# One load for both edge sorts, with counting, projection and read-back run beside the two placings

## The chip, the cores and the metric

The kernel runs on 1 core of one Trainium2 chip. The metric is the device time of one execution in microseconds (us); the median of the runs is compared. PE is TensorE, DVE is VectorE, ACT is ScalarE, POOL is GpSimd, SP is SyncE; SPq and POOLq are the issues of DMAs by SP and POOL.

## The reference: what is computed

Four layers of a graph network on 6250 nodes with 256 features and 100000 edges (arrays `src`, `dst`, a relation, a weight). Every layer normalizes the rows, takes the ReLU and adds its result to `x`. Of the first layer, which the change touches, this much matters:

```python
h = jnp.maximum(_layernorm(x, axis=-1), 0.0)
xh = (h @ W).reshape(N, 8, 32)
a_src = jnp.einsum('nhd,hd->nh', xh, att_src)
a_dst = jnp.einsum('nhd,hd->nh', xh, att_dst)
e = jax.nn.leaky_relu(a_src[src] + a_dst[dst], 0.2)
m = jax.ops.segment_max(e, dst)          # softmax over the edges of one dst
...
x = x + batch_norm(segment_sum(alpha * xh[src], dst) + bias) + h
```

Layer 1 is an attention grouped by `src`, layers 2 and 3 sum over `dst`. So the kernel needs the edges ordered by `dst` and by `src`.

## The kernel before, in words

Each order is made by `sort_edges` (L142), called once for `dst` with four words an edge and once for `src` with two. It has three blocks (in a block each engine has its own stream of instructions; a block ends with a barrier of all engines).

1. *Preparation and counting* (L190 to L322). SP loads the key and the other words (L137 to L139) and writes a fill pattern over the slot table in DRAM (L198). The key is split into a high and a low digit, PE turns the digits and words so that an edge stands in a partition, and ACT keeps them. DVE then makes one-hot rows of both digits for 98 groups of 8 x 128 edges (L529 in `one_hot`), and PE sums their products into a 98 x 64 histogram (L298). The histogram goes through DRAM (`bounce`: L200, L202), DVE works out where each node's edges start (L250 to L259), and this goes through DRAM again (L204, L206). A chain behind it makes the table of tiles (`tile_f`, `tile_of`, L262 to L274).
2. *Placing* (L345 to L481), group by group. DVE makes the one-hot rows again; PE turns them (L398), adds up the counts so far (L405, L408), compares the edges of a group (L417), and looks up each edge's place (L432 to L436); DVE reads the index off (L366 to L375); ACT keeps tables (L459 to L463) and stages the words (L465) in a ring of four buffers, which waits until the scatters of four groups before have landed; POOL scatters the words, 8 indirect DMAs of 128 edges a group (L476), 784 in all.
3. *Read-back* (L485 to L509). SP loads the slot table (L488), PE turns it (L498), DVE keeps the words (L506).

The order of the work around it is that of `gnn_kernel` (L1895 on): the load of `x` (`load_nodes`, L612, a block of its own), the sort by `dst`, the sort by `src`, `layer_norm_stats` (L627, DVE: `bn_stats` L645, then a chain up to L661), `attention_scalars` (L677: normalized rows times folded attention weights, 49 node tiles, result stored to DRAM at L699), and `project_and_gather` (L764). In this last one ACT makes the normalized rows (L839 is their store), PE multiplies them with W (L874), DVE adds them to `x` (L926), and then the per-edge scalars are fetched for 104 groups of 8 columns: the first 60 (`pool_groups`) by POOL with indirect DMAs (L830), the other 44 by PE and DVE with one-hot products (L943 to L965), after the projection on those engines. Nothing of this is planned at run time: each engine runs its stream in the order written.

The DMAs that SP issues all go through one queue. `slots_by_dst` has 832 x 128 slots of four words, `slots_by_src` as many of two. The fill tile of L198 is as wide as the slot, so that each partition writes one run of 13312 or 6656 bytes.

Of the kernel before, what the change touches and what calls it, by code (L numbers as in the profile page):

```python
# [23 lines left out]
U = 8  # L24
# [100 lines left out]
def edge_rows(array_dram):  # L125

    full = (KB - 1) * RB * P
    rest = E // P - (KB - 1) * RB
    return (array_dram[0:full].rearrange("(k r e) -> r k e", r=RB, e=P),
            array_dram[full:full + rest * P].rearrange("(r e) -> r e", e=P),  # L130
            array_dram[full + rest * P:E].rearrange("(r e) -> r e", r=1), rest)


def load_edges(sp, tile, array_dram, sem):

    blocks, rows, tail, rest = edge_rows(array_dram)
    sp.dma_start(tile[:, 0:KB - 1, :], blocks).then_inc(sem, 16)  # L137
    sp.dma_start(tile[0:rest, KB - 1, :], rows).then_inc(sem, 16)
    sp.dma_start(tile[rest:rest + 1, KB - 1, 0:E % P], tail).then_inc(sem, 16)  # L139


def sort_edges(nc, c, name, key_dram, fields, words, slots_dram, bounce_dram, out):  # L142

    with ExitStack() as ctx:
        s = Scope(nc, ctx, name)
        key = s.sb("key", [RB, KB, P], I32)
        digit = s.sb("digit", [RB, KB, P], I32)
        digit16 = s.sb("digit16", [RB, 2, KB, P], F16)
        rows = s.sb("rows", [RB, words, KB, P])

        hi = s.sb("hi", [P, EC], F16)
        lo = s.sb("lo", [P, EC], F16)
        iota_hi = s.sb("iota_hi", [P, HI, 2], F16)
        iota_lo = s.sb("iota_lo", [P, LO, 2], F16)
        pay = s.sb("pay", [P, EC, words])
        fill = s.sb("fill", [P, ST, words])
        out.tile_f = s.sb("tile_f", [P, ST])

        hot_hi = s.sb("hot_hi", [P, 4, U // 2, HI, 2], F16)
        hot_lo = s.sb("hot_lo", [P, 4, U // 2, LO, 2], F16)  # L160
        ps = s.psum("ps", [P, 8, 512])
        arrays, convert = fields(s)

        s_load, s_pad, s_fill, s_init = (s.sem(x) for x in ("load", "pad", "fill", "init"))
        s_prep, s_digit, s_words, s_turn, s_kept = (s.sem(x) for x in ("prep", "digit", "words", "turn", "kept"))
        s_hot, s_counted = s.sem("hot"), s.sem("counted")
        s_count, s_bounce, s_start = s.sem("count"), s.sem("bounce"), s.sem("start")
        s_base, s_mm = s.sem("base"), s.sem("base_mm")
        tiles_f = s.sb("tiles_f", [NT, 1])
        tiles_i = s.sb("tiles_i", [NT, 1], I32)  # L170
        total = s.sb("total", [NT, 1])
        base = s.sb("base", [NT, 1])
        first = s.sb("first", [NT, P])
        after = s.sb("after", [NT, P])
        reached = s.sb("reached", [NT, ST])
        iota_t = s.sb("iota_t", [NT, ST], I32)
        iota_tf = s.sb("iota_tf", [NT, ST])
        count98 = s.sb("count98", [HI, LO])
        start98 = s.sb("start98", [HI, LO])
        s_iota = s.sem("iota")  # L180
        hist = ps[0:HI, 7, 0:LO]
        HALF = ST // 2
        packed = s.sb("packed", [1, ST // PACK])
        UNITS = 4 + 2 * words
        halfs = ((0, 4), (4, KB))

        def column(hot, j, u):
            return hot[:, j, u // 2, :, u % 2]

        with nc.Block() as block:  # L190
            @block.sync
            def _(sp):
                sp.wait_ge(s_pad, 1 + len(arrays))
                load_edges(sp, key, key_dram, s_load)
                for tile, array_dram in arrays:
                    load_edges(sp, tile, array_dram, s_load)
                sp.wait_ge(s_fill, 2)
                sp.dma_start(slots_dram.rearrange("(p t) w -> p t w", p=P), fill[:, :, :]).then_inc(s_init, 16)  # L198
                sp.wait_ge(s_count, 1)
                sp.dma_start(bounce_dram[0], count98[:, :]).then_inc(s_bounce, 16)  # L200
                sp.wait_ge(s_bounce, 16)
                sp.dma_start(out.count[:, :], bounce_dram[0].rearrange("(n h) l -> n (h l)", h=2)).then_inc(s_bounce, 16)  # L202
                sp.wait_ge(s_start, 1)
                sp.dma_start(bounce_dram[1].rearrange("(n h) l -> n (h l)", h=2), out.start[:, :]).then_inc(s_bounce, 16)  # L204
                sp.wait_ge(s_bounce, 48)
                sp.dma_start(start98[:, :], bounce_dram[1]).then_inc(s_bounce, 16)  # L206
                sp.wait_ge(s_bounce, 64)
                sp.wait_ge(s_init, 16)

            @block.gpsimd  # L210
            def _(pool):
                pool.memset(key[:, KB - 1, :], NPAD - 1).then_inc(s_pad, 1)
                for tile, _ in arrays:
                    pool.memset(tile[:, KB - 1, :], 0).then_inc(s_pad, 1)
                pool.memset(fill[:, :, 0:words - 1], 0.0).then_inc(s_fill, 1)
                pool.memset(fill[:, :, words - 1:words], -1.0).then_inc(s_fill, 1)
                pool.iota(iota_t[:, :], pattern=[[1, ST]], base=0, channel_multiplier=0).then_inc(s_iota, 1)

            @block.vector
            def _(dve):  # L220
                done = [0]

                def link(ins):

                    done[0] += 1
                    ins.then_inc(s_prep, 1)
                    dve.wait_ge(s_prep, done[0])

                dve.tensor_copy(iota_hi[:, :, :], c.iota[:, 0:HI].unsqueeze(2).to_broadcast([P, HI, 2]))
                dve.tensor_copy(iota_lo[:, :, :], c.iota[:, 0:LO].unsqueeze(2).to_broadcast([P, LO, 2]))  # L230
                dve.wait_ge(s_load, 48 * (1 + len(arrays)))
                link(dve.tensor_scalar(digit[:, :, :], key[:, :, :], LO_BITS, None, ALU.arith_shift_right))
                dve.tensor_copy(digit16[:, 0, :, :], digit[:, :, :]).then_inc(s_digit, 1)
                dve.wait_ge(s_digit, 1)
                link(dve.tensor_scalar(digit[:, :, :], key[:, :, :], LO - 1, None, ALU.bitwise_and))
                dve.tensor_copy(digit16[:, 1, :, :], digit[:, :, :]).then_inc(s_digit, 1)
                convert(dve, rows, s_words)
                dve.tensor_copy(rows[:, words - 1, :, :], key[:, :, :]).then_inc(s_words, 1)
                dve.wait_ge(s_kept, 4)

                def hot(g, j):
                    wait(dve, s_counted, g - 3)
                    one_hot(dve, iota_hi, iota_lo, s_hot, hi, lo, hot_hi, hot_lo, g, j)
# [3 lines left out]
                dve.tensor_copy(count98[:, :], hist).then_inc(s_count, 1)  # L247
                dve.wait_ge(s_bounce, 32)

                link(dve.tensor_reduce(total[:, :], out.count[:, :], AX.X, ALU.add))  # L250
                link(dve.tensor_scalar(tiles_f[:, :], total[:, :], float(P - 1), None, ALU.add))
                link(dve.tensor_copy(tiles_i[:, :], tiles_f[:, :]))
                link(dve.tensor_scalar(tiles_i[:, :], tiles_i[:, :], 7, None, ALU.arith_shift_right))
                dve.tensor_copy(tiles_f[:, :], tiles_i[:, :]).then_inc(s_base, 1)
                link(dve.tensor_tensor_scan(after[:, :], c.ones[0:NT, :], out.count[:, :], 0.0, ALU.mult, ALU.add))
                link(dve.tensor_tensor(first[:, :], after[:, :], out.count[:, :], ALU.subtract))
                dve.wait_ge(s_mm, 1)
                link(dve.tensor_copy(base[:, :], ps[0:NT, 1, 0:1]))
                dve.scalar_tensor_tensor(out=out.start[:, :], in0=base[:, :].to_broadcast([NT, P]), scalar=float(P),  # L259
                                         in1=first[:, :], op0=ALU.mult, op1=ALU.add).then_inc(s_start, 1)  # L260
                dve.wait_ge(s_iota, 1)
                link(dve.tensor_copy(iota_tf[:, :], iota_t[:, :]))  # L262
                dve.tensor_scalar(reached[:, :], iota_tf[:, :], base[:, 0:1], None, ALU.is_ge).then_inc(s_base, 1)
                dve.wait_ge(s_mm, 2)
                for h in range(2):
                    last = dve.tensor_scalar(out.tile_f[:, h * HALF:(h + 1) * HALF], ps[:, 2 + h, 0:HALF], -1.0, None,
                                             ALU.add)
                    link(last)
                nt4 = out.tile_f[0:1, :].rearrange("p (q k) -> p q k", k=PACK)
                link(dve.tensor_copy(packed[:, :], nt4[:, :, PACK - 1]))  # L270
# [323 lines left out]
def started(g, lag):  # L594

    return not (isinstance(g, int) and g < lag)
# [1386 lines left out]
```

## Time and profile before

| what | us |
|---|---|
| median of 3 runs | 9694.98 (9694.97 to 9700.7) |
| the profiled execution | 9702.36 |
| its span, first to last instruction | 9700.6 |
| busy: PE, DVE, ACT, POOL | 6076.4, 4933.9, 1984.5, 5653.7 |

The kernel is a row of stages, so the shares of busy time over the whole span say little; the stages are read from the timeline. Between the first instruction and the end of the first layer's fetch of scalars lie the two sorts. The chain of work that the page follows back from the last instruction reaches only to the last stage.

### The profile page before, as it was taken

Reading aid. Unit: us, or ns where it says so; the run is one execution under the profiler, and the core shown is the slowest. Engines: PE = TensorE matmul, PEld = TensorE weight load, DVE = VectorE, ACT = ScalarE, POOL = GpSimd, SP = SyncE. Lnnn points to the kernel's source line nnn. Section 1 sums busy time; section 2 is a strip of 40 time slices with the busy share of each in tenths; the row PEclk is TensorE's granted clock in tenths of the full one; section 3 lists DMA queues with packets and bytes.
Section 4 is the critical chain, followed back from the end, with each engine's and each line's share of the span. In section 5 each row is a group of like instructions: output and inputs, shape, how many; then the busy total and the mean of one; then the engine's idle time right before and its main releaser. Section 6 shows DMA issues by size and latency. Waiting matters only on the chain. (4 is left out here: it accounts for less than half of the span.)

```text
span 9700.6 us, 143332 instructions
## 1 busy us (share of the span) xinstructions
PE 6076.4 (63%) x29801; PEld 4298.6 (44%) x29801; DVE 4933.9 (51%) x11338; ACT 1984.5 (20%) x4865; POOL 5653.7 (58%) x5849
## 2 busy tenths in 40 slices
PE   5555464554663488884663888869995555545553
PEld 5444353443431355553552665524444444334443
DVE  5333353333895366665783666642225555634444
ACT  1111111111111355542212555412210000100000
POOL 2777547773773577770664777700007777267775
PEclk7666666665996688886986888889996777777776
DMA  1000000000100344440102334423333333333334
GB/s 41 2 2 2 15 1 1 1 1 7 34 7 4 91 106 106 107 101 5 31 3 50 105 105 106 100 100 151 151 151 100 103 103 104 69 115 97 98 98 97
DMA packets 533537, 647.59 MB, mean 67 GB/s; under 512 B 362868, under 2 KB 419226, under 8 KB 526682
## 3 DMA queue, kind: packets, MB, share of 16 engines
q0 software_dynamic: 239680, 441.98, 18.2%
q1 hardware_dynamic: 279546, 190.90, 6.2%
q10 hardware_dynamic: 14112, 12.85, 0.4%
q14 instruction: 171, 1.40, 0.1%
q8 instruction: 28, 0.46, 0.0%
HBM read 470.72 MB, written 164.60 MB: 65 GB/s over the span
## 5 line engine op out<-in xcount | busy, mean ns | idle before, releaser
L1355 POOL DMA_INDIRECT sum_rows<-rows,sum_idx x3328 | 3238.9, 973 | 2294.7 <-DMA sum_idx<-c_by_dst_src_rel 986.8
L1426 PE MATMUL sum_ps<-sum_rows,sum_sel 128*128 128x256 f32 x3328 | 1211.9, 543 | 1051.7 <-DMA sum_rows<-rows,sum_idx 1051.7
L1426 PEld LDWEIGHTS sum_ps<-sum_rows,sum_sel 128*128 128x128 f32 x3328 | 929.1, 286 | 1334.9 <-issue 825.9
L1534 PE MATMUL sum_ps<-sum_rows,sum_sel 128*128 128x264 f32 (+1 forms) x3328 | 1255.5, 508 | 316.5 <-DVE layer_acc L1579 287.9
L1402 DVE TENSOR_TENSOR c_acc<-c_acc,sum_ps 128x256 f32 x1664 | 700.8, 421 | 1156.6 <-PE sum_ps L1426 971.8
L830 POOL DMA_INDIRECT proj_ring<-small,proj_idx x832 | 797.4, 958 | 647.3 <-DMA proj_idx<-c_by_src_dst 272.1
L1534 PEld LDWEIGHTS sum_ps<-sum_rows,sum_sel 128*128 128x128 f32 x3328 | 679.8, 236 | 737.0 <-DVE layer_acc L1579 379.8
L1571 DVE TENSOR_TENSOR sum_rows<-sum_rows 128x256 f32<-128x256 f32 x1664 | 701.2, 422 | 529.2 <-DMA sum_rows<-rows,sum_idx 527.8
L476 POOL DMA_INDIRECT slots_by_dst<-sort_dst_stage,sort_dst_idx x784 | 756.1, 964 | 367.1 <-issue 231.6
L476 POOL DMA_INDIRECT slots_by_src<-sort_src_stage,sort_src_idx x784 | 759.4, 969 | 358.1 <-issue 231.6
L1579 DVE TENSOR_TENSOR layer_acc<-layer_acc,sum_ps 128x264 f32 (+1 forms) x1664 | 709.5, 426 | 279.4 <-issue 172.7
L1828 PE MATMUL proj_ps<-proj_w,proj_h_t 128*128 128x512 f32 x1960 | 851.4, 593 | 0.1
L898 PE MATMUL proj_ps<-layer_att,proj_hot_t 128*128 128x196 f32 (+1 forms) x1664 | 486.9, 448 | 215.6 <-DVE proj_masked L957 140.9
L1828 PEld LDWEIGHTS proj_ps<-proj_w,proj_h_t 128*128 128x128 f32 x1960 | 369.4, 190 | 447.7 <-issue 447.2
L1774 DVE COPY proj_stage<-proj_ps 128x512 f32<-128x512 f32 x245 | 169.5, 692 | 669.2 <-PE proj_ps L1828 669.2
L898 PEld LDWEIGHTS proj_ps<-layer_att,proj_hot_t 128*128 128x128 f32 x1664 | 321.6, 214 | 349.0 <-DVE proj_masked L957 262.8
L1526 PEld LDWEIGHTS sum_ps<-sum_own,sum_sel_t 128*128 128x128 f32 x3328 | 394.2, 194 | 99.0 <-issue 86.8
L1526 PE MATMUL sum_ps<-sum_own,sum_sel_t 128*128 128x16 f32 (+1 forms) x3328 | 408.2, 261 | 23.4 <-ACT sum_sel_t L1490 17.2
L957 DVE TENSOR_TENSOR proj_masked<-proj_ps,proj_hot_hi 128x392 f32<-128x392 f32 x592 | 419.7, 824 | 5.9 <-PE proj_ps L898 5.8
L405 PE MATMUL sort_src_ps<-sort_src_rest,c_ident 98*98 98x512 f16 x98 | 63.9, 652 | 460.4 <-DVE sort_src_rest L355 460.4
L405 PE MATMUL sort_dst_ps<-sort_dst_rest,c_ident 98*98 98x512 f16 x98 | 63.9, 652 | 449.4 <-DVE sort_dst_rest L355 449.4
L355 DVE TENSOR_TENSOR sort_dst_rest<-sort_dst_ps,sort_dst_near 98x64 f16<-98x64 f32 x97 | 21.8, 225 | 579.6 <-ACT sort_dst_near L459 579.5
(347 smaller groups left out, 9444.8 us busy)
## 6 DMA issues: line engine op xcount, KB each, us to landing
rows<-proj_stage SPq DMA_DIRECT2D x49, 2560.0 KB
sum_rows<-rows,sum_idx POOLq DMA_INDIRECT x3328
proj_ring<-small,proj_idx POOLq DMA_INDIRECT x832
slots_by_dst<-sort_dst_stage,sort_dst_idx POOLq DMA_INDIRECT x784, 2.1
slots_by_src<-sort_src_stage,sort_src_idx POOLq DMA_INDIRECT x784, 2.1
rows<-proj_rows ACTq DMA_DIRECT2D x98, 128.0 KB
sum_own<-layer_pair SPq DMA_DIRECT2D x416, 8.0 KB
sum_own<-layer_pair SPq DMA_DIRECT2D x416, 4.0 KB
```

The costliest lines, as they stand in the source:

```text
L476: pool.indirect_dma_start(slots_dram, bass.IndirectOffsetOnAxis(ap=idx[:, j, u:u + 1], axis=0), stage[:, j, u, :], None).then_inc(s_scat[j ...
L830: pool.indirect_dma_start(ring[:, j, u, :], None, small_dram, bass.IndirectOffsetOnAxis(ap=idx[:, j, u:u + 1], axis=0)) \
L898: mm = pe.matmul(to.rearrange("p (t h) -> p t h", h=H), hot_t[:, j % 2, b * B + i, :], c.att[:, :, 0:H], start=True, stop=True)
L957: ins = dve.tensor_tensor(masked[:, t:t + IN_BANK, :, :].rearrange("p u h t -> p u t h"), look[:, b % 2 * 2 + i, 0:IN_BANK * NT * H] .rear ...
L1355: pool.indirect_dma_start(rows[:, j % 2, u, 0:D], None, table_dram, bass.IndirectOffsetOnAxis(ap=idx[:, j, u:u + 1], axis=0)).then_inc(s_g ...
L1402: dve.tensor_tensor(acc, acc, ps[:, u % BANKS, 0:D], ALU.add).then_inc(s_acc, 1)
L1426: pe.matmul(ps[:, u % BANKS, 0:D], sel[:, j % 2, u, :], rows[:, j % 2, u, :], start=True, stop=True).then_inc(s_agg, 1)
L1526: mm = pe.matmul(look[:, u, :], sel_t[:, u, :], own[:, j, u, :], start=True, stop=True)
L1534: pe.matmul(ps[:, BANK0 + u % BANKS, 0:W], sel[:, j, u, :], rows[:, j % 2, u, 0:W], start=True, stop=True).then_inc(s_agg, 1)
L1571: dve.tensor_tensor(r, r, rows[:, j % 2, u, D:W].unsqueeze(2).to_broadcast([P, H, D // H]), ALU.mult).then_inc(s_msg, 1)
L1579: dve.tensor_tensor(acc, acc, ps[:, BANK0 + u % BANKS, 0:W], ALU.add).then_inc(s_acc, 1)
L1828: mm = pe.matmul(ps[:, 2 + m % RING, :], h_t[:, k, half, :], w[:, half, m * 512:(m + 1) * 512], start=half == 0, stop=half == 1)
```

## The change

- `count_edges` takes the place of `load_nodes` and of the first block of the sort by `src`: one block loads `src`, `dst`, relation, weight, `x`, W and the attention vectors, counts the `src` keys, folds the attention weights into 16 columns beside W, and ends with the norm's statistics. Both fill patterns lie in one tile of five words, of which words 0 to 1 and 1 to 4 are stored to the two slot tables, by SP, ahead of the histogram's way through DRAM.
- `place_first` places the `src` order. Beside its first 48 groups it counts the `dst` keys, two groups for each; beside the other groups it projects layer 0, one node tile for each, W and attention columns in one product of 272 columns. `look`, the PSUM tile of the lookups, has one buffer in place of two.
- `place_second` places the `dst` order, and reads the `src` slots back after its first four groups.
- `read_back` reads the `dst` slots back by itself, through two PSUM banks in place of eight.
- In layer 0 `layer_norm_stats`, `attention_scalars` and the projection in `project_and_gather` are gone; `pool_groups` is 52 in place of 60. Layer 1 keeps all of them.

```diff
+def count_edges(nc, c, a, edges, starts, fills, w, w_loads, att_drams, heads, fold):
...
+        fill = s.sb("fill", [P, ST, 5])
...
             def _(sp):
+                sp.wait_ge(s_pad, 4)
+                load_edges(sp, src, a["src"], s_src)
+                load_edges(sp, dst, a["dst"], s_dst)
+                load_edges(sp, rel, a["edge_type_20"], s_rel)
+                load_edges(sp, norm, a["edge_weight1"].rearrange("e w -> (e w)"), s_norm)
+                sp.wait_ge(s_zero, 1)
+                sp.dma_start(c.x[:, 0:NT - 1, :], a["x"][0:(NT - 1) * P, :].rearrange("(t p) d -> p t d", p=P)) \
+                    .then_inc(s_x, 16)
+                sp.dma_start(c.x[0:LAST, NT - 1, :], a["x"][(NT - 1) * P:N, :]).then_inc(s_x, 16)
+                for to, of in w_loads:
+                    sp.dma_start(to, of).then_inc(s_w, 16)
+                for i in range(2):
+                    sp.dma_start(vec[:, i, :], att_drams[i].partition_broadcast(P)).then_inc(s_w, 16)
+                sp.wait_ge(s_fill, 3)
+                sp.dma_start(fills[0].rearrange("(p t) w -> p t w", p=P), fill[:, :, 0:2]).then_inc(s_init, 16)
+                sp.dma_start(fills[1].rearrange("(p t) w -> p t w", p=P), fill[:, :, 1:5]).then_inc(s_init, 16)
+                starts.sp_counts(sp, edges)
+                starts.sp_starts(sp, edges)
+                sp.wait_ge(s_init, 32)
...
             def _(dve):
...
+                edge_groups(dve, hot)
+                dve.wait_ge(s_counted, EG)
+                dve.tensor_copy(edges.count98[:, :], hist).then_inc(starts.s_count, 1)
+                dve.wait_ge(s_w, 16 * (len(w_loads) + 2))
...
+                starts.dve_starts(dve, c, base_ps)
+                dve.wait_ge(s_x, 32)
+                stat.dve_rows(dve, c, st)
+                stat.dve_moments(dve, c, st)
+                starts.dve_relative(dve, edges, 0)
+                stat.dve_scales(dve, c)
...
+class Projecting:
+    def act_step(self, act, n, k):
...
+            act.copy(self.rows[:, k, :], self.product[:, 0:D]).then_inc(self.s_rows, 1)
+            act.copy(c.att[:, bass.ds(m, 1), :].squeeze(1), self.product[:, D:self.W]).then_inc(self.s_att, 1)
...
+            act.copy(self.h_t[:, k, :, :], self.turned.rearrange("p (a b) -> p a b", a=2)).then_inc(self.s_h_t, 1)
...
+            hidden_rows(act, c, self.h, n, k).then_inc(self.s_h, 1)
...
+PROJECT_FROM = 48
+def place_first(nc, c, edges, words, slots_dram, w, heads, table_dram, small_dram, starts):
...
+        def steps(eng, placing, counting, projecting, between):
+            def first(i):
+                for j in range(4):
+                    placing(i * 4 + j, j)
+                    for k in range(2):
+                        counting(i * 8 + 2 * j + k, k)
+            loop(eng, PROJECT_FROM // 4, first)
...
+            def second(i):
+                for j in range(4):
+                    placing(i * 4 + j + PROJECT_FROM, j)
+                    projecting(i * 4 + j, j % 2)
...
+def place_second(nc, c, edges, words, slots_dram, first, first_words, first_slots):
...
             def _(sp):
+                rb.sp_load(sp)
...
             def _(dve):
+                rb.dve_reached(dve)
+                edge_groups(dve, lambda g, j: pl.dve_body(dve, g, j),
+                            after_first=lambda: (rb.dve_tiles(dve), rb.dve_split(dve)))
+                pl.dve_end(dve)
...
+def sort_and_project(nc, c, a, by_src, by_dst, slots_by_src, slots_by_dst, bounce_src, bounce_dst, heads, rows_dram,
+                     small_dram):
...
+        count_edges(nc, c, a, edges, starts[0], (slots_by_src, slots_by_dst), w, w_loads, att, heads, w[:, :, D:])
+        place_first(nc, c, edges, slice(2, 4), slots_by_src, w, heads, rows_dram, small_dram, starts[1])
+        place_second(nc, c, edges, slice(0, 4), slots_by_dst, by_src, 2, slots_by_src)
+    read_back(nc, c, "back_dst", by_dst, 4, slots_by_dst)
...
-        load_nodes(nc, c, a["x"])
-        sort_edges(nc, c, "sort_dst", a["dst"], dst_fields(a["src"], a["edge_type_20"], a["edge_weight1"]), 4,
-                   slots_by_dst, bounce_dst, by_dst)
-        sort_edges(nc, c, "sort_src", a["src"], src_fields(a["dst"]), 2, slots_by_src, bounce_src, by_src)
...
+                    project_and_gather(nc, c, "look0", None, rows, idx, heads, small, gathered, pool_groups=52)
```

## Rows read from the trace of the kernel before

**Rows 1.** Timeline, POOL: first and last scatter of each placing (start, duration, engine, line)

```profile
157.03 1.14 POOL L476 DMA_INDIRECT slots_by_dst<-sort_dst_stage,sort_dst_idx  x1 [128.44 <-DVE sort_dst_idx L375]
...
1150.80 0.96 POOL L476 DMA_INDIRECT slots_by_dst<-sort_dst_stage,sort_dst_idx  x1 [0.30 <-issue]
...
1305.58 0.99 POOL L476 DMA_INDIRECT slots_by_src<-sort_src_stage,sort_src_idx  x1 [119.52 <-DVE sort_src_idx L375]
...
2302.64 0.96 POOL L476 DMA_INDIRECT slots_by_src<-sort_src_stage,sort_src_idx  x1 [0.30 <-issue]
```

**Rows 2.** Timeline, one group in the middle of the `dst` placing

```profile
604.92 0.22 ACT L465 COPY sort_dst_stage<-sort_dst_pay 128x32 f32 x1 [6.25 <-DMA slots_by_dst<-sort_dst_stage,sort_dst_idx]
...
608.59 0.17 DVE L375 TENSOR_SCALAR sort_dst_idx<-sort_dst_pos 128x8 uint32<-128x8 f32 x1
...
609.22 0.42 DVE L529 TENSOR_TENSOR sort_dst_hot_lo<-sort_dst_iota_lo,sort_dst_lo 128x512 f16<-128x512 f16 x1
...
610.61 0.62 PE L398 MATMUL sort_dst_ps<-c_ident,sort_dst_hot_hi 128*98 128x128 f16 x8
...
615.20 0.22 ACT L465 COPY sort_dst_stage<-sort_dst_pay 128x32 f32 x1 [6.00 <-DMA slots_by_dst<-sort_dst_stage,sort_dst_idx]
```

**Rows 3.** Timeline, SP and DVE, from the start to the `dst` placing

```profile
3.35 12.52 SPq L623 DMA_DIRECT2D c_x<-in_x  x1
24.31 0.34 SPq L137 DMA_DIRECT2D sort_dst_key<-in_dst  x1
...
39.37 0.37 SPq L198 DMA_DIRECT2D slots_by_dst<-sort_dst_fill  x1
...
129.23 0.22 DVE L247 COPY sort_dst_count<-sort_dst_ps 98x64 f32<-98x64 f32 x1 [0.96 <-PE sort_dst_ps L298]
...
134.91 0.26 SPq L204 DMA_DIRECT2D bounce_dst<-c_by_dst_start  x1
...
143.34 0.19 DVE L348 TENSOR_SCALAR sort_dst_rel<-sort_dst_start 98x64 f32<-98x64 f32 x1 [0.53 <-PEq L190]
```

**Rows 4.** Timeline, SP, PEld and DVE, from the end of the `dst` placing to the fetch stage

```profile
1162.57 0.31 SPq L488 DMA_DIRECT2D sort_dst_back<-slots_by_dst  x1
1174.93 5.50 PEld L498 LDWEIGHTS sort_dst_ps<-c_ident,sort_dst_back 104*128 104x128 f32 x32 [65.93 <-issue]
...
1292.25 0.20 DVE L348 TENSOR_SCALAR sort_src_rel<-sort_src_start 98x64 f32<-98x64 f32 x1 [0.54 <-PEq L190]
...
2316.12 0.31 SPq L488 DMA_DIRECT2D sort_src_back<-slots_by_src  x1
...
2329.09 16.10 DVE L645 BATCH_NORM_STATS2 ln_stats<-c_x 128x6 f32<-128x256 f32 x49
...
2349.21 0.21 DVE L661 SCALAR_TENSOR_TENSOR c_shift<-ln_mean,c_rstd 128x49 f32<-128x49 f32 x1
...
2423.34 1.86 SPq L814 DMA_DIRECT2D proj_idx<-c_by_dst_src  x3
```

**Rows 5.** Timeline, POOL and DVE, the fetch of the scalars in layer 0

```profile
2954.32 0.95 POOL L830 DMA_INDIRECT proj_ring<-small,proj_idx  x1 [0.30 <-issue]
...
3034.26 0.94 POOL L830 DMA_INDIRECT proj_ring<-small,proj_idx  x1 [0.30 <-issue]
...
2517.41 0.40 DVE L943 TENSOR_TENSOR proj_hot_hi<-proj_iotas,proj_hi 128x392 f16<-128x392 f16 x1
...
2967.42 1.79 DVE L965 TENSOR_REDUCE layer_gathered<-proj_masked 128x32 f32<-128x1568 f32 x1
```

**Rows 6.** DMA view, 2416 to 2422 us (40 slices): layer 0's `small`, runs of 32 bytes

```profile
GB/s 0 0 0 0 0 0 0 15 65 57 55 54 54 54 54 55 54 55 55 55 54 55 54 55 54 55 55 55 54 55 55 51 7 0 0 0 0 0 0 0
```

**Rows 7.** DMA view, 4612 to 4622 us (40 slices): layer 1's `small`, runs of 16 bytes

```profile
GB/s 0 0 0 0 0 20 29 27 27 27 26 20 20 13 11 9 13 10 11 7 5 4 7 4 4 7 7 8 7 9 7 12 7 16 13 11 3 0 0 0
DMA packets 6288, 0.10 MB, mean 10 GB/s; under 512 B 6288, under 2 KB 6288, under 8 KB 6288
```

**Rows 8.** Timeline, PE, first node tiles of the projection in layer 0

```profile
2427.16 2.07 PE L874 MATMUL proj_ps<-project_w,proj_h_t 128*128 128x256 f32 x4 [1.96 <-DVE proj_h_t L923]
```

More of the change, by code:

```diff
@@ L127, in edge_rows, with load_edges @@
+def load_edges(sp, tile, array_dram, sem):
     full = (KB - 1) * RB * P
     rest = E // P - (KB - 1) * RB
[L129 to L139, printed above, removed]
@@ L159, in sort_edges @@
         hot_hi = s.sb("hot_hi", [P, 4, U // 2, HI, 2], F16)
         hot_lo = s.sb("hot_lo", [P, 4, U // 2, LO, 2], F16)
+        vec = s.sb("vec", [P, 2, D])
+        prod = s.sb("prod", [P, 2, 2, D])
         ps = s.psum("ps", [P, 8, 512])
[L162 to L166, printed above, removed]
@@ L178, in sort_edges @@
-        count98 = s.sb("count98", [HI, LO])
-        start98 = s.sb("start98", [HI, LO])
-        s_iota = s.sem("iota")
+        s_dst, s_src, s_rel, s_norm, s_pad = (s.sem(x) for x in ("dst", "src", "rel", "norm", "pad"))
+        s_fill, s_init, s_zero, s_x, s_w = (s.sem(x) for x in ("fill", "init", "zero", "x", "w"))
+        s_digit, s_digit16, s_word, s_turn, s_kept = (s.sem(x) for x in ("digit", "digit16", "word", "turn", "kept"))
+        s_hot, s_counted, s_prod, s_fold = (s.sem(x) for x in ("hot", "counted", "prod", "fold"))
@@ L324, in sort_edges @@
-        assert HI * 2 <= P * 2 and U * LO == 512
-        rel98 = s.sb("rel98", [HI, LO])
-        near = s.sb("near", [HI, 2, LO], F16)
-        rest = s.sb("rest", [HI, 2, LO], F16)
-        sums = s.sb("sums", [HI, 2, U, LO], F16)
-        hot_t = s.sb("hot_t", [HI, 2, U, P], F16)
-        same = s.sb("same", [P, 2, U, P], F16)
-        picked = s.sb("picked", [P, U, LO])
-        pos = s.sb("pos", [P, U])
-        idx = s.sb("idx", [P, 4, U], U32)
-        stage = s.sb("stage", [P, 4, U, words])
@@ L335, in sort_edges @@
-        tr = ps[:, 0, :].bitcast(F16).rearrange("p (u e) -> p u e", u=U)
-        prefix = ps[0:HI, 1, :].rearrange("p (u e) -> p u e", u=U)
-        table = ps[0:HI, 2, 0:LO]
-        eq = ps[:, 3:5, :].rearrange("p b (u e) -> p (b u) e", u=4)
-        look = ps[:, 5:7, :].rearrange("p b (u e) -> p b u e", u=U)
-        s_hot2, s_tr, s_hot_t, s_eq, s_same = (s.sem(x) for x in ("hot2", "tr", "hot_t", "eq", "same"))
-        s_table, s_near, s_rest, s_pre, s_sums = (s.sem(x) for x in ("table", "near", "rest", "pre", "sums"))
@@ L515, in edge_groups, with four @@
+def edge_groups(eng, body, after_first=None):
+    def four(i):
+        for j in range(4):
+            body(i * 4 + j, j)
+    four(0)
+    if after_first is not None:
+        after_first()
+    with eng.Fori(1, EG // 4) as i:
+        four(i)
     for g in range(EG // 4 * 4, EG):
```

927 lines of the change are left out of this document (584 added, 343 removed).

## The prediction

> **What bounds the kernel now.** I read the timeline first, by engine and for the stages that the change touches. In each placing POOL issues its 784 scatters back to back: from the first to the last one 993.8 us pass for `dst` and 997.1 us for `src`, 1.27 us a scatter, 10.15 us a group [rows 1]. One group in the middle shows how far the other engines are from being the bound [rows 2]: ACT stages a group at 604.92, having waited 6.25 us for scatters to land; the index comes at 608.59, DVE's one-hot rows end at 609.64, PE has turned the next group at 611.2, and then all three wait for the landing at 615.2. About 6.3 of 10.3 us are used, so there is room for work that needs no POOL. Around the placings lies the contrary: stages in which POOL has nothing to do and one chain of DVE, PE and small DMAs runs. Until the `dst` placing starts 143.3 us pass [rows 3]; between the `dst` slots' read-back and the start of the `src` placing 129.7; from the `src` read-back to the fetch of the scalars 107.2 [rows 4]. These 380 us are what the change attacks. The fetch stage is shared between POOL and DVE [rows 5]. Last I read the DMA view of two stores with short runs [rows 6, 7], because the change makes the fill into such stores.
>
> **The change part by part**, against the profiled execution (9702.36 us, 1.76 above its span and 7.4 above the median of the runs, a shift that I carry over).
>
> *Load and counting.* Today `x` is loaded alone (3.35 to 24.31), then SP issues four edge arrays in 15.1 us [rows 3]. Now the arrays go first, from about 3.6 us (four small memsets ahead), and `x` follows at 18.7 us. The load of `x` takes 21 us as it does today, W and the vectors about 1 us, so the fills reach the queue at about 40.5 us. Counting starts some 24 us earlier than now, its own length is the same, and it ends near 105 us in place of 129.2.
>
> *The fills.* This is the term that decides. The tile has five words a slot and two or four are stored, so the runs are 8 and 16 bytes, where today a partition is one run of 13312 or 6656 bytes. That is 832 x 128 = 106,496 runs a table, 212,992 in all. The trace has a store of 32-byte runs: 6272 of them in 26 slices of 0.15 us, 3.9 us, or 0.62 ns a run [rows 6]. It also has one of 16-byte runs: 6288 packets (each run is one, with 16 over), in 32 slices of 0.25 us, 8.0 us, or 1.27 ns [rows 7]. The second starts at 27 to 29 GB/s, the same packets a second as the first, then sinks; its last 24 slices average 8.5 GB/s, 1.88 ns a run. So both fills take between 132 us (0.62 ns) and 400 us (1.88 ns). I take 1.27 ns, the mean of the row that has the runs' size and direction, 270 us. The lower end stays open because those 16-byte runs lie 2048 bytes apart for a partition, and the fill's are consecutive; the upper end because the slow part is the later one and the fills are 17 times longer.
>
> A rule speaks against this edit. The Trainium skill ("DMA: Bandwidth & Descriptors", Measured) counts about 10.5 ns for each packet of a small transfer; by that the estimate for both fills would be 2236 us, and the total 11571, far slower. Here the trace differs: 6288 packets in 8.0 us are 1.27 ns each [rows 7], so the sum stays with the row.
>
> *What waits behind them.* The histogram's way through DRAM is issued by SP behind the fills, in the same queue, and DVE cannot go on to the norm's statistics before it returns, as `dve_starts` stands ahead of them. So the exposed chain is: fills, then 5.7 us from histogram to starts [rows 3], then 20.3 us of statistics (2329.09 to 2349.42) [rows 4], then a barrier of 0.7. The first placing begins at 40.5 + 270.5 + 26.7 = 337.7 us, in place of 143.3. Without the fills it would be at about 132.
>
> *First placing.* Counting adds four one-hot rows a group on DVE, 1.8 us (a pair takes 0.9: 608.76 to 609.64 [rows 2]), and 16 small products on PE; the projection adds one node tile: 2.07 us of products at the slow clock [rows 8], transposes, three copies on ACT and an addition on DVE. Cover: the 4 us of each group that everybody but POOL waits. POOL stays the bound, and its gap-free pace is kept. Two costs show: the first index comes about 4 us later, as two counts stand before each of the first groups on PE, and POOL's scatters are a little slower beside a busier DVE (1.269 against 1.273 us between the two placings [rows 1]; 3 us for the whole). Together +7 us; below nothing is excluded, as the same scatters are issued, and +15 is the other end. The 49 row stores go to SP's queue, 10 us apart, and nobody waits for them before the block's end. The single `look` buffer makes a lookup wait for the reading of the group before, which ended 2 us ahead of it.
>
> *Between the placings.* The second preparation and the first read-back, 129.7 us [rows 4], shrink to 2.6 (freeing semaphores twice, and the index ramp and its comparison ahead of the first group). The `src` read-back runs after the first four groups, about 10 us of DVE. It is covered since POOL has its first two groups, 20 us, queued by then; uncovered it would cost up to 10.
>
> *After the second placing.* 107.2 us become the `dst` read-back alone: 12.4 us of loading (1162.57 to 1174.93 [rows 4]), about 9 of turning and copying through two banks, 1 of barrier: 22.6.
>
> *Fetch.* POOL's share falls from 60 groups to 52: the last 64 gathers, 79.9 us, go (2954.32 to 3034.26). DVE's rises from 44 to 52. Its 44 took 451.8 us (2517.41 to 2969.21), 10.27 each, so 52 take 534 us and, as no projection precedes them, end about 5 us after POOL's 52 but within the 9 us that the stage takes to close. Gain 79.9 us [rows 5].
>
> *Sum.* Taken away: 143.3 + 129.7 + 107.2 + 79.9 = 460.1. Put in their place: 337.7 + 7 + 2.6 + 22.6 = 369.9. Gain 90.2 us: 9612.2 for the profiled execution, **9605** for the median.
>
> **The rivals.**
> 1. *Fills at the pace of the 32-byte store.* For: the 16-byte store holds this pace for its first 1.75 us, and consecutive runs may be joined on their way. Against: the sinking. 132 us in place of 270: 9466.
> 2. *Slower: the fills keep the sunken pace.* The exposed place is the wait of the histogram behind them. They decide from 361 us on, 1.69 ns a run, where the gain of all other parts is used up. For: 8.5 GB/s in the last three quarters of [rows 7], and that half the runs have only 8 bytes. Against: the store's runs hit the same stretch from all partitions at once. At 1.88 ns: 9735; at 2.15 ns: 9792. The Trainium skill ("DMA: Bandwidth & Descriptors", Specifications) says that under 512 bytes the DMA engines read, modify and write; the trace agrees for 16 bytes, not for 32, which did not slow down.
> 3. *The fills hide.* If the histogram's DMA overtook them and they landed meanwhile, the placing would start at 132 us: 9399. Against: the block waits for both fills anyway. So this needs fills of under 65 us, below the shortest row.
> 4. *The first placing is no longer bound by POOL.* With PE at its slow clock throughout, a group with a node tile comes to about 11.3 us on the path near, counts, sums, lookup, product, turn; 1.2 us over POOL's 10.15 for 49 groups: 9664. Against: PE's own work adds to 8.7 us, and its next group waits for ACT anyway.
>
> That the change doesn't do what it says is not a case here: the stages are gone from the listing.
>
> **How the numbers follow.** Forecast (1.0 to 1.6 ns a run, 9547 to 9675): 0.33. Rival 1: 0.26. Rival 2 from 1.6 ns on: 0.32, of which 0.06 within 0.2% of no change. Rival 3: 0.04. Rival 4: 0.05, of which 0.01 within 0.2%. A measurement of this kernel can tell about 0.2%, 19 us, from no change. Faster: 0.33 + 0.26 + 0.04 + 0.04 = 0.67; the same 0.07; slower 0.26. The range reaches from 9430 (rival 1 with 36 us to spare for the other terms) to 9790 (2.15 ns); outside lie rival 3 and the fills that are slower still, about 0.16.
>
> **What would show it.** In the profile after: two SP fills with 212,992 short packets between 40 and some 310 us, DVE idle from about 105 us until they end, then 5.7 and 20.3 us of chain. If DVE's histogram copy is followed by `dve_starts` within 10 us, the fill term is wrong. Scatters without gaps, 784 in about 1000 us, in both placings; if gaps show in the second half of the first placing, rival 4 holds. No `src` read-back between the placings; 23 us between second placing and fetch; POOL's and DVE's parts of the fetch ending within 10 us of each other, near 541 us after its start. The prediction is wrong if the fills take under 200 or over 350 us, whatever the rest does.

## The result, and the profile after

The changed kernel is slower: 10098.47 us median against 9697.84 us for the kernel before, run beside it; the ratio is 1.0414, with a 95% interval of 1.0399 to 1.043. The forecast was 9605, with a range up to 9790. The profiled execution has a span of 10101.1 us, 400.5 above that of the kernel before (9700.6).

The timeline of the changed kernel, SP's queue, from the two fills to the histogram's way back (start, duration, engine, line):

```profile
37.47 0.70 SPq L433 DMA_DIRECT2D slots_by_src<-begin_fill  x1
38.21 441.50 SPq L434 DMA_DIRECT2D slots_by_dst<-begin_fill  x1
479.76 338.05 SPq L186 DMA_DIRECT2D bounce_src<-edges_count  x1
827.82 0.28 SPq L188 DMA_DIRECT2D c_by_src_count<-bounce_src  x1
```

The same stretch on DVE:

```profile
145.40 0.23 DVE L481 COPY edges_count<-begin_ps 98x64 f32<-98x64 f32 x1 [1.79 <-PE begin_ps L165]
...
830.26 0.28 DVE L207 TENSOR_REDUCE edges_by_src_total<-c_by_src_count 49x1 f32<-49x128 f32 x1 [682.25 <-DMA c_by_src_count<-bounce_src]
...
832.33 16.09 DVE L551 BATCH_NORM_STATS2 begin_stats<-c_x 128x6 f32<-128x256 f32 x49
...
852.51 0.21 DVE L577 SCALAR_TENSOR_TENSOR c_shift<-begin_mean,c_rstd 128x49 f32<-128x49 f32 x1
```

The DMA view of the first 800 us, in slices of 20 us:

```profile
DMA  3999999999999999999999949999999999999999
GB/s 85 334 11 2 2 2 2 2 2 2 2 2 2 2 2 2 2 2 2 2 2 2 2 1 5 5 5 5 5 5 5 5 5 5 5 5 5 5 5 5
DMA packets 218532, 11.03 MB, mean 14 GB/s; under 512 B 208644, under 2 KB 218530, under 8 KB 218530
```

Three things are to be seen. From 40 us on the DMA engines are at least 90% busy (but for one slice between the two fills) and move 2 GB/s, from about 480 us 5 GB/s: first the 8-byte runs, then the 16-byte ones. SP is held even in issuing: 441.50 us for the second fill and 338.05 us for the histogram, which stands behind both in the queue. And DVE, done with counting at 145.40, waits 682.25 us for the histogram. From the first fill's issue to the reading back of the histogram 790 us pass; less some 3 us for the histogram's own store that is 787 us for 212,992 runs, 3.70 ns a run.

POOL's timeline of the changed kernel, the first and last scatter of both placings and the last gather of layer 0:

```profile
867.63 1.36 POOL L377 DMA_INDIRECT slots_by_src<-place_stage,place_idx  x1 [858.73 <-DVE place_idx L286]
...
1869.21 0.96 POOL L377 DMA_INDIRECT slots_by_src<-place_stage,place_idx  x1 [0.30 <-issue]
...
1897.87 0.98 POOL L377 DMA_INDIRECT slots_by_dst<-place_stage,place_idx  x1 [13.81 <-DVE place_idx L286]
...
2891.16 0.96 POOL L377 DMA_INDIRECT slots_by_dst<-place_stage,place_idx  x1 [0.30 <-issue]
...
3460.74 0.94 POOL L1157 DMA_INDIRECT look_ring<-small,look_idx  x1 [0.30 <-issue]
```

And SP's load of the first gather indices, with DVE's first work of the stage that follows the fetch:

```profile
2926.41 2.35 SPq L1141 DMA_DIRECT2D look_idx<-c_by_dst_src  x3
```

```profile
3467.77 0.23 DVE L1438 COPY max_stage<-c_by_dst_dst 128x128 f32<-128x128 f32 x1 [0.92 <-PEq L77]
```

Against [rows 1, 4, 5] these give, stage by stage:

| stage, by its rows | before | after | change | forecast |
|---|---|---|---|---|
| to the first scatter | 157.0 | 867.6 | +710.6 | +194.4 |
| first to last scatter, both placings | 1990.8 | 1994.9 | +4.0 | +7 |
| between the placings | 154.8 | 28.7 | -126.1 | -127.1 |
| last scatter to the fetch's first index | 120.7 | 35.3 | -85.4 | -84.6 |
| fetch, to POOL's last gather | 610.9 | 534.3 | -76.6 | -79.9 |
| sum | | | +426.5 | -90.2 |

(The forecast of the first row runs to the start of the placing; the 4 us that the prediction gave to a later first index stand in the +7 of the second row.) One row holds the whole error. The spans differ by 400.5 us, 26 less than the sum: the later stages gain that, mostly in the last layer's sum, which the change doesn't touch. Its 832 gathers last 1027 ns each before and 997 after. From its first gather to its last that stretch took 1115.3 us before, 1093.7 after, and 1092.1 to 1105.1 in the eight profiles of new code made here; why was not pursued.

### The profile page after: what moved, and what is told of

Read it like the earlier page. It is cut to its first block and busy times, and to the rows that moved or that the text cites. A ratio compares the mean times of both kernels' runs of the same rounds, so it can differ in the third digit from the quotient of the medians.

```text
span 10101.1 us, 142371 instructions
## 1 busy us (share of the span) xinstructions
PE 6031.8 (60%) x29685; PEld 4240.3 (42%) x29685; DVE 4941.2 (49%) x11231; ACT 1996.0 (20%) x4967; POOL 5579.8 (55%) x5782
## 3 DMA queue, kind: packets, MB, share of 16 engines
q14 instruction: 173, 1.42, 0.0%
## 5 line engine op out<-in xcount | busy, mean ns | idle before, releaser
L377 POOL DMA_INDIRECT slots_by_src<-place_stage,place_idx x784 | 763.9, 974 | 1097.3 <-DVE place_idx L286 863.0
L377 POOL DMA_INDIRECT slots_by_dst<-place_stage,place_idx x784 | 755.6, 964 | 252.4 <-issue 231.9
L265 DVE TENSOR_TENSOR place_rest<-place_ps,place_near 98x64 f16<-98x64 f32 x194 | 43.5, 224 | 1059.3 <-ACT place_near L364 1059.3
L1157 POOL DMA_INDIRECT proj_ring<-small,proj_idx x352 | 337.9, 960 | 378.8 <-DMA proj_idx<-c_by_src_dst 272.1
L313 PE MATMUL place_ps<-place_rest,c_ident 98*98 98x512 f16 x196 | 121.7, 621 | 620.6 <-DVE place_rest L265 620.5
L1157 POOL DMA_INDIRECT look_ring<-small,look_idx x416 | 405.5, 975 | 151.4 <-issue 126.4
L1227 PE MATMUL look_ps<-layer_att,look_hot_t 128*128 128x392 f32 x832 | 344.4, 562 | 160.7 <-DVE look_masked L1284 125.9
L1853 PE MATMUL sum_ps<-sum_own,sum_sel_t 128*128 128x16 f32 (+1 forms) x3328 | 408.9, 261 | 23.6 <-ACT sum_sel_t L1817 14.9
L317 PE MATMUL place_ps<-place_hot_lo,place_hot_hi 128*98 128x512 f16 (+7 forms) x1568 | 385.9, 417 | 0.0
```

The costliest lines, as they stand in the source:

```text
L317: mm = pe.matmul(self.prefix[:, u:U, :], column(self.hot_hi, j, u), column(self.hot_lo, j, u).unsqueeze(1).to_broadcast([P, U - u, LO]), s ...
L377: pool.indirect_dma_start(self.slots_dram, bass.IndirectOffsetOnAxis(ap=self.idx[:, j, u:u + 1], axis=0), self.stage[:, j, u, :], None).th ...
L1157: pool.indirect_dma_start(ring[:, j, u, :], None, small_dram, bass.IndirectOffsetOnAxis(ap=idx[:, j, u:u + 1], axis=0)) \
L1227: mm = pe.matmul(to.rearrange("p (t h) -> p t h", h=H), hot_t[:, j % 2, b * B + i, :], c.att[:, :, 0:H], start=True, stop=True)
L1853: mm = pe.matmul(look[:, u, :], sel_t[:, u, :], own[:, j, u, :], start=True, stop=True)
```

## The experiments

**A tile of its own for each fill** (contig). The runs are again 6656 and 13312 bytes; nothing else changes.

```diff
-        fill = s.sb("fill", [P, ST, 5])
+        fill_src = s.sb("fill_src", [P, ST, 2])
+        fill_dst = s.sb("fill_dst", [P, ST, 4])
...
-                sp.dma_start(fills[0].rearrange("(p t) w -> p t w", p=P), fill[:, :, 0:2]).then_inc(s_init, 16)
-                sp.dma_start(fills[1].rearrange("(p t) w -> p t w", p=P), fill[:, :, 1:5]).then_inc(s_init, 16)
...
+                sp.dma_start(fills[0].rearrange("(p t) w -> p t w", p=P), fill_src[:, :, :]).then_inc(s_init, 16)
+                sp.dma_start(fills[1].rearrange("(p t) w -> p t w", p=P), fill_dst[:, :, :]).then_inc(s_init, 16)
```

> The changed kernel with a fill tile of its own for each table, so that a partition is again one run of 6656 or 13312 bytes. Theory (the 8- and 16-byte runs are the whole loss, and they also slowed the counting, by code that loads late): counting ends near 105 us in place of 145, the histogram comes back within 6 us, the first placing begins near 132 us in place of 854, the whole takes about 9377 us. First rival (the counting is slow for a reason of its own): counting still ends at 145, the placing begins near 172, the whole takes 9417. Second rival (the way through DRAM waits behind any fill, or the fill was not what held it): the placing still begins later than 300 us, the whole takes over 9540.

Measured: 9372.66 us median, a ratio to the kernel before of 0.9664 (0.9648 to 0.9681). SP's queue in the timeline of contig:

```profile
37.49 0.43 SPq L434 DMA_DIRECT2D slots_by_src<-begin_fill_src  x1
37.96 0.43 SPq L435 DMA_DIRECT2D slots_by_dst<-begin_fill_dst  x1
104.65 0.33 SPq L186 DMA_DIRECT2D bounce_src<-edges_count  x1
106.03 0.28 SPq L188 DMA_DIRECT2D c_by_src_count<-bounce_src  x1
109.85 0.26 SPq L193 DMA_DIRECT2D bounce_src<-c_by_src_start  x1
```

and its first scatter on POOL:

```profile
145.48 1.36 POOL L377 DMA_INDIRECT slots_by_src<-place_stage,place_idx  x1 [136.63 <-DVE place_idx L286]
```

The histogram leaves at 104.65 and is back at once, and the first scatter comes 722.2 us earlier than in the changed kernel, of the 725.8 us that the medians differ. The runs of the fill are the whole loss, and this version beats both kernels. Both rivals fall. The counting's delay went too; the waits of DVE from 38 to 146 us in the changed kernel:

```profile
DVE begin_hot_hi L157 <- remote: 21.9, 6, 6.2
DVE begin_hot_hi L157 <- PE begin_ps L165: 16.6, 16, 2.4
DVE edges_count L481 <- PE begin_ps L165: 1.8, 1, 1.8
```

In contig only one wait of 1.0 us is left. What "remote" stands for the profile doesn't say, so my reading of it as code that loads late was not shown; that the short runs bring the delay was.

**The price of a run by itself** (probe). The kernel of contig with twelve stores ahead of it, to tables of their own, each waited for before the next.

```diff
+        for n in (2, 4, 8, 16):
+            yield dram(f"next_{n}", (P * R, n)).rearrange("(p t) w -> p t w", p=P), strided[:, :, 0:n]
...
+        yield dram("across_4", (P * R, 4)).rearrange("(t p) w -> p t w", p=P), strided[:, :, 0:4]
+        for n in (5, 16, 128):
+            yield (dram(f"apart_{n}", (P * R, n)).rearrange("(p t) w -> p t w", p=P)[:, :, 0:4],
+                   near[:, :].rearrange("p (t w) -> p t w", w=4))
```

> The kernel of contig with twelve stores ahead of everything, one after the other, each waited for: 26624 runs of 8, 16, 32 and 64 bytes (208 for a partition, source 80 bytes apart, destination without gaps), 13312 of 128, 3328 of 512; 26624 of 16 bytes with neighbours in different partitions; 26624 of 16 bytes from a source without gaps to places 20, 64 and 512 bytes apart; 6272 of 16 and of 32 bytes across partitions. The fills of the changed kernel took 786 us for 212992 runs, 3.69 ns a run. Theory A (a price for each run whatever its length): 98 us for every case of 26624, 49 and 12 us for those with 128 and 512 bytes, 23 us for 6272. Theory B (neighbouring runs get in each other's way in DRAM): 98 us without gaps, but 17 to 34 us (0.62 to 1.27 ns) for the runs 512 bytes apart. Theory C (the strided source is what costs): 17 to 34 us for all three cases with a source without gaps. Theory D (only the first few thousand runs are quick): 6272 runs take 8 us for 16 and 4 us for 32 bytes as in the kernel before, every long case goes on at 3.7 ns. Should 32 bytes be the bound between cheap and dear, the cases of 32 and 64 bytes take 17 us and those of 8 and 16 bytes 98.

Measured, the windows of probe from each store's issue to the next one's (window, its length, then no work on any engine, the granted clock, the DMA engines' share and GB/s), in the order of the text above:

```profile
7.14:113.06 105.92, 0.00 (x0) 0.00 (x0) 0.00 (x0) 0.00 (x0) 0.00 (x0) 1.00 1.55 2
113.06:195.07 82.01, 0.00 (x0) 0.00 (x0) 0.00 (x0) 0.00 (x0) 0.00 (x0) 1.00 1.66 5
195.07:216.31 21.24, 0.00 (x0) 0.00 (x0) 0.00 (x0) 0.00 (x0) 0.00 (x0) 1.00 1.17 40
216.31:237.57 21.26, 0.00 (x0) 0.00 (x0) 0.00 (x0) 0.00 (x0) 0.00 (x0) 1.00 0.87 80
237.57:250.00 12.43, 0.00 (x0) 0.00 (x0) 0.00 (x0) 0.00 (x0) 0.00 (x0) 1.00 0.83 137
250.00:256.61 6.61, 0.00 (x0) 0.00 (x0) 0.00 (x0) 0.00 (x0) 0.00 (x0) 1.00 0.85 258
256.61:297.46 40.85, 0.00 (x0) 0.00 (x0) 0.00 (x0) 0.00 (x0) 0.00 (x0) 1.00 1.58 10
297.46:387.46 90.00, 0.00 (x0) 0.00 (x0) 0.00 (x0) 0.00 (x0) 0.00 (x0) 1.00 1.66 5
387.46:431.60 44.14, 0.00 (x0) 0.00 (x0) 0.00 (x0) 0.00 (x0) 0.00 (x0) 1.00 1.58 10
431.60:469.51 37.91, 0.00 (x0) 0.00 (x0) 0.00 (x0) 0.00 (x0) 0.00 (x0) 1.00 1.54 11
469.51:486.46 16.95, 0.00 (x0) 0.00 (x0) 0.00 (x0) 0.00 (x0) 0.00 (x0) 1.00 0.91 6
```

The twelfth, 6272 runs of 32 bytes, took 7.6 us up to the first issue of the next block. Divided by the 26,624 runs, without gaps, 8 bytes cost 3.98 ns, 16 bytes 3.08, 32 and 64 bytes 0.80: a step, not a price for each run (A falls). The same 16 bytes across partitions cost 1.53 ns, and 20, 64 and 512 bytes apart 3.38, 1.66 and 1.42: neighbours make up half of the price (B holds for that half), and a source without gaps helps nothing (C falls). Theory D falls too, but a part of it is seen. The DMA view of probe from 465 to 495 us, in slices of 0.75 us, shows the 6272 runs of 16 bytes and then those of 32:

```profile
GB/s 8 4 4 0 0 0 0 20 27 14 9 8 6 2 4 5 7 5 3 6 11 7 1 0 0 0 0 0 0 5 54 51 51 51 51 4 0 0 0 0
```

The 16-byte runs start at up to 27 GB/s, as in [rows 7], and sink within some 2 us. They are written in about 12 us (17 from issue to next issue), where the same measure gave 8.0 in the kernel before [rows 7]; the difference stays unexplained. The 32-byte runs take some 4 us, as in [rows 6].

**Which runs are dear** (lengths). Ten stores more, of other lengths and distances.

```diff
+        for n in (3, 6, 7, 8, 12):
+            yield dram(f"next_{n}", (P * R, n)).rearrange("(p t) w -> p t w", p=P), strided[:, :, 0:n]
+        for n in (9, 12):
+            yield dram(f"apart_{n}", (P * R, n)).rearrange("(p t) w -> p t w", p=P)[:, :, 0:8], strided[:, :, 0:8]
...
```

> The kernel of contig with ten stores ahead of everything, each waited for: 26624 runs of 12, 24, 28, 32 and 48 bytes without gaps in the destination; 26624 of 32 bytes, 36 and 48 bytes apart; 6272 of 16 and of 32 bytes across partitions from a source 32 bytes apart (as in the kernel before), and 6272 of 16 bytes without gaps in a partition. The probe showed 82 us for 16 bytes and 21 for 32, without gaps. Theory (what counts is a run of at least 32 bytes, wherever it begins): 12, 24 and 28 bytes take 60 to 95 us, 32 and 48 take 21, and so do both cases with runs of 32 bytes apart. Rival (what counts is whether a place of 32 or 64 bytes in DRAM is written whole by one run): 32 bytes without gaps 21 us, but 24, 28 and 48 bytes and the runs 36 and 48 bytes apart take 60 to 95. Further rival (a price that falls evenly with the length): 24 bytes takes about 50 us, half way. For 6272 runs: 8 and 4 us across partitions as in the kernel before if the probe's 17 us came of its source, 17 again if not; without gaps 19 us (3.08 ns) if the dear price holds from the first run on.

Measured, four of the windows of lengths (24, 32 and 48 bytes without gaps, 32 bytes 36 apart; columns as above):

```profile
114.46:208.80 94.34, 0.00 (x0) 0.00 (x0) 0.00 (x0) 0.00 (x0) 0.00 (x0) 1.00 1.74 7
...
307.30:328.55 21.25, 0.00 (x0) 0.00 (x0) 0.00 (x0) 0.00 (x0) 0.00 (x0) 1.00 1.17 40
328.55:402.58 74.03, 0.00 (x0) 0.00 (x0) 0.00 (x0) 0.00 (x0) 0.00 (x0) 1.00 1.70 17
402.58:496.00 93.42, 0.00 (x0) 0.00 (x0) 0.00 (x0) 0.00 (x0) 0.00 (x0) 1.00 1.81 9
```

All cases of 26,624 runs:

| run, distance in bytes | us | ns a run |
|---|---|---|
| 12, 12 | 107.3 | 4.03 |
| 24, 24 | 94.3 | 3.54 |
| 28, 28 | 98.5 | 3.70 |
| 32, 32 | 21.3 | 0.80 |
| 48, 48 | 74.0 | 2.78 |
| 32, 36 | 93.4 | 3.51 |
| 32, 48 | 47.6 | 1.79 |

My theory falls: 32 bytes that begin anywhere cost up to 3.51 ns, and 48-byte runs are dearer than 32-byte ones. So does the even price, as 24 bytes cost more than 16. The rival holds, for places of 32 bytes (a place is a stretch that begins at a multiple of 32 bytes; I take it that each table begins on one). Its times were met but for 28 bytes, 3.5 us above its 95, and for the runs 48 bytes apart, 47.6 us where it gave 60 or more: half of these runs begin on a place. Cheap are the runs that write whole places; dear is a place written in part, most of all if the run that the same partition writes next falls into it too (16 bytes: 3.08 ns without gaps; 1.66 where nothing else writes the place, 64 bytes apart; 1.53 where other partitions write the rest). The mechanism behind this no trace shows.

Of the 6272 runs, those of 16 bytes across partitions, now from a source as in the kernel before, took 18.3 us from issue to next issue, so the source is not why the kernel before was quicker. Those of 32 bytes took 6.1 (4 were expected), and those of 16 bytes without gaps 23.6 up to the next block (19 were expected).

**The same runs in another order** (across).

```diff
-                sp.dma_start(fills[0].rearrange("(p t) w -> p t w", p=P), fill[:, :, 0:2]).then_inc(s_init, 16)
-                sp.dma_start(fills[1].rearrange("(p t) w -> p t w", p=P), fill[:, :, 1:5]).then_inc(s_init, 16)
+                sp.dma_start(fills[0].rearrange("(t p) w -> p t w", p=P), fill[:, :, 0:2]).then_inc(s_init, 16)
+                sp.dma_start(fills[1].rearrange("(t p) w -> p t w", p=P), fill[:, :, 1:5]).then_inc(s_init, 16)
```

> The changed kernel with the same short runs from the same tile, but laid over the tables the other way: neighbouring places come from neighbouring partitions, so that the runs that one partition writes one after the other lie 1024 or 2048 bytes apart. Theory (short runs are dear above all where the next one falls right behind it; the run labelled probe showed 1.53 ns in place of 3.08 for 16 bytes): both fills take about 326 us in place of 786, the first placing begins near 391 us, the whole takes about 9635 us, less than the kernel before. Rival (the price hangs on the number and the size of the runs alone): as in the changed kernel, 786 us and about 10098.

Measured: 9644.39 us median, 0.9945 (0.9923 to 0.9968) of the kernel before. SP's queue in the timeline of across:

```profile
37.70 0.76 SPq L433 DMA_DIRECT2D slots_by_src<-begin_fill  x1
38.50 170.01 SPq L434 DMA_DIRECT2D slots_by_dst<-begin_fill  x1
208.56 160.55 SPq L186 DMA_DIRECT2D bounce_src<-edges_count  x1
373.70 0.28 SPq L188 DMA_DIRECT2D c_by_src_count<-bounce_src  x1
```

With the same number of runs of the same sizes the fills take 333 us, 1.56 ns a run. So the order of the addresses alone is worth 454 us, and turns the loss into a gain of 0.55%. The rival falls.

**Runs of 32 bytes** (wide).

```diff
-        fill = s.sb("fill", [P, ST, 5])
+        fill_src = s.sb("fill_src", [P, ST // 4, 5, 2])
+        fill_dst = s.sb("fill_dst", [P, ST // 2, 10])
...
+                sp.dma_start(fills[0].rearrange("(p t k) w -> p t (k w)", p=P, k=4),
+                             fill_src[:, :, 0:4, :].rearrange("p t k w -> p t (k w)")).then_inc(s_init, 16)
+                sp.dma_start(fills[1].rearrange("(p t k) w -> p t (k w)", p=P, k=2), fill_dst[:, :, 0:8]).then_inc(s_init, 16)
```

> The changed kernel with fills still out of a tile with gaps, but in runs of 32 bytes (four slots of the src table, two of the dst table): 26624 and 53248 runs, 79872 in all, in place of 212992, the bytes being the same. Theory (the step lies between 16 and 32 bytes; the probe showed 0.80 ns a run at 32): both fills take about 64 us and end near 102 us, before the counting does, so that they are hidden: first placing near 132 to 137 us, 9372 to 9380 us in all, as with a tile without gaps. Rival (a price for each run, 3.69 ns): 295 us, first placing near 360, 9604 us in all.

Measured: 9373.03 us median, 0.9664 (0.9636 to 0.9692). The DMA view of wide from 30 to 140 us, in slices of 2.75 us:

```profile
DMA  9998999999958999999999999300000000000000
GB/s 348 350 351 164 80 44 43 43 43 43 31 35 49 48 47 43 43 43 43 43 44 43 43 43 43 11 1 9 9 17 1 0 0 0 0 0 0 0 0 0
```

The fills run from 38 to 99 us and end before the counting, whose histogram leaves at 104.79. A tile with gaps is no loss in itself, if its runs fill places of 32 bytes.

**Another queue** (queue). Both fills, unchanged, are issued by ACT behind its copies.

```diff
-                sp.dma_start(fills[0].rearrange("(p t) w -> p t w", p=P), fill[:, :, 0:2]).then_inc(s_init, 16)
-                sp.dma_start(fills[1].rearrange("(p t) w -> p t w", p=P), fill[:, :, 1:5]).then_inc(s_init, 16)
...
+                act.dma_start(fills[0].rearrange("(p t) w -> p t w", p=P), fill[:, :, 0:2]).then_inc(s_init, 16)
+                act.dma_start(fills[1].rearrange("(p t) w -> p t w", p=P), fill[:, :, 1:5]).then_inc(s_init, 16)
```

> The changed kernel with both fills (unchanged, with short runs) issued by ACT behind its copies, so that the histogram's way through DRAM has SP's queue to itself. Theory (what the histogram waits for is the queue, and the block waits for the fills anyway): the histogram is back within 10 us of its copy, starts and statistics are done long before the fills land, the first placing begins about 5 us after they do, near 835 us, some 20 us sooner than in the changed kernel; about 10080 us in all. Rival (the DMA engines themselves are taken, whatever the queue): the histogram takes tens to hundreds of us to come back, and the start moves by less than 10 us.

Measured: 10047.28 us in one run. SP's queue in the timeline of queue:

```profile
122.27 0.34 SPq L186 DMA_DIRECT2D bounce_src<-edges_count  x1
158.46 0.29 SPq L188 DMA_DIRECT2D c_by_src_count<-bounce_src  x1
194.50 0.26 SPq L193 DMA_DIRECT2D bounce_src<-c_by_src_start  x1
228.96 0.31 SPq L196 DMA_DIRECT2D edges_start<-bounce_src  x1
```

Both are true in part. The histogram no longer waits for the fills to end, but beside them the ways of histogram and starts to DRAM, one store each, take 36 and 34 us where contig's take 1.4. The first scatter comes at 811.48, 56 us earlier, more than my 20: the fills are issued 11.5 us sooner, and starts and statistics now run beside them. The block still waits for the fills.

**Double work beside the placing** (twice). DVE writes each one-hot row of the counting a second time into a spare buffer, PE multiplies each node tile twice.

```diff
+                    one_hot(dve, edges, 1, s_again, again_hi, again_lo, m, k)
                     one_hot(dve, edges, 1, s_hot, hot_hi, hot_lo, m, k)
...
-            for half in range(2):
+            for half in (0, 1, 0, 1):
                 mm = pe.matmul(self.product, self.h_t[:, 1 - k, half, :], self.w[:, half, :],
```

> The kernel of contig with the work beside the first placing made heavier: DVE builds the one-hot rows of every counted group twice (0.98 us more for each, two in each of 48 groups, 94 us of DVE in all), and PE multiplies every node tile twice (98 products more, at 0.64 us and their weight loads some 65 us in all). Theory (POOL's scatters bound the placing and 4 us of a group are free on the other engines): nothing of it shows, the 784 scatters again take 1000 to 1006 us, 9370 to 9380 us in all. Rival (the cover is used up by what the change put there): up to 94 us more in the first half and 65 in the second, 9440 to 9530 us.

Measured: 9414.3 us median. The groups of scatters in the first half of the first placing, first in contig, then in twice (line, engine, operation, count, busy, mean ns):

```profile
L377 POOL DMA_INDIRECT slots_by_src<-place_stage,place_idx x384 | 378.5, 986 | 253.4 <-DVE place_idx L286 140.6 <-issue 112.8
```

```profile
L377 POOL DMA_INDIRECT slots_by_src<-place_stage,place_idx x384 | 399.2, 1040 | 254.1 <-DVE place_idx L286 141.6 <-issue 112.5
```

The first half took 516.3 us in place of 495.6, the second 506.7 in place of 505.1. So PE's 65 us are hidden but for 1.6, and of DVE's 94 us 20.7 show. They show where I had not looked: not as a wait for an index, since the idle times agree to 1 us, but in the scatters, which last 54 ns longer each, and 384 times 54 ns is 20.7 us. Of the 34.6 us between the two profiled spans, 22.4 lie in this placing, 2.0 in the second and 7.3 in the last layer's sum, whose length varies from run to run here. "Nothing of it shows" was too strong, and the rival's "up to 94" and 65 us were far too much.

## Why the prediction was wrong

**The fills.** This is the step that failed. I took 1.27 ns a run, from the store of 16-byte runs [rows 7], and they cost 3.70. That this term decides, and that its cost shows as the histogram's wait, was right. The point from which the change loses was near: 1.69 ns forecast, 1.81 by across, which gains 53 us with fills of 333 us. Rival 2 named the way, fills slower than the row's mean, but its price stopped at 2.15 ns, and it rested on a pace that sinks with time, not on the order of the addresses. With 787 us in place of 270 the sum gives 10122, and of the 23 us left most are those of the last layer. What misled me was a difference that I saw and turned the wrong way round. The store of [rows 7] has neighbouring runs in different partitions, the fill has them one behind the other. I took that as a reason for the lower end, and across shows that it is what the fill pays for: 1.56 ns in one order, 3.70 in the other. In the row's own order the price would have lain inside the forecast's 1.0 to 1.6 ns. The argument against rival 2, that the store's runs "hit the same stretch from all partitions at once", fell with it. The 32-byte row [rows 6] was no lower end for runs of 8 and 16 bytes at all, as a step lies between (0.80 ns for whole places of 32 bytes, 3.5 for 24 or 28 bytes).

The rule that I set aside, about 10.5 ns for each packet by the Trainium skill ("DMA: Bandwidth & Descriptors", Measured), stands there for loads issued by GpSimd and gave an estimate of 2236 us. The fills took 787 us, so its direction was right and its size 2.8 times too large. The Trainium skill ("DMA: Bandwidth & Descriptors", Specifications) also says, as rival 2 has it, that under 512 bytes the DMA engines read, modify and write. By price the step is not at 512 here: whole places of 32 bytes cost 0.80 ns in runs of 32 and 64 bytes and 0.93 in runs of 128, and dear are the places written in part. Whether they are read first no trace shows.

**What waits behind them** held: histogram, starts and statistics stood behind the fills, and without the fills the way from the histogram's issue to the first scatter takes 40.8 us in contig, by my terms 26.7 and 13.7 [rows 1, 3], 40.4.

**Counting** was forecast to end near 105 us. It ended at 145 beside the fills and at 104.65 in contig, which cost nothing here as DVE waited anyway.

**Both placings** took 4.0 us more, for +7. Of the two costs in it, the first index came not 4 us but some 0.4 us later (the 40.8 above for 40.4), and POOL's slower scatters cost 4.0 for 3: in the first half of the `src` placing they last 970 ns before and 988 after, which is 6.9 us, and the other stretches took 2.9 less. Rival 4 fell: the second half, with the projection, took 505.3 us, where it took 507.7 before. Its condition, PE at its slow clock throughout, did not hold there: the mean granted clock was 0.74, between the levels of 0.5 (1.2 GHz) and 1 (2.4 GHz). With the products doubled (twice, at 0.82) the same half still took only 1.6 us more.

**Between the placings, the read-back and the fetch** came within 1.0, 0.8 and 3.3 us. The fetch stage ended 541.4 us after its first index load, for 541.

## What to carry to other kernels

Before a store takes a slice of a wider tile, work out the length of one run, count the runs, and see whether each fills whole places of 32 bytes and what the next one writes: one word more for each slot in the tiles, five against six, decided over 720 us here. A row of the trace prices another transfer only if size, count and order of addresses agree; where one differs, that difference goes into both ends of the range. And a slow store was paid here by what was queued behind it, by another queue's short transfers (36 us for 1.4), and by the engine that issued it (441 us).

## What the runs showed that was not expected

- Issuing can hold the engine: 441.50 us for the second fill, 338.05 for a small store behind it on SP; issued by ACT the second fill held ACT for 440.85.
- 32-byte runs 36 bytes apart cost 3.51 ns, without gaps 0.80: leaving out bytes made the store slower, as the runs no longer fall on whole places.
- While the dense short runs were written, DVE and PE lost some 40 us of counting, though neither waited for a DMA; in across, with the same runs in the other order, they lost none. TensorE's clock is not the reason: it was granted at 0.50 (1.2 GHz) in this stretch and at 1.00 in contig, but wide counted at 0.50 as fast as contig (its histogram left at 104.79).
- POOL's scatters last longer beside more DVE work: 970, 986 and 1040 ns (before, contig, twice) with 186, 264 and 340 us of it beside 384 or 385 of them. From contig to twice the edit changes only DVE's work in that stretch.
